# A transformer block on one core: the end of attention re-laid, batch 1's inverses on ScalarE's queue

### What does this kernel compute?

```python
def attention(x):                      # w_attn, w_proj, adapter_wte, gating
    q, k, v = split(x @ w_attn.T); q, k = rope(q), rope(k)
    y = softmax(causal(q @ k.T / sqrt(16))) @ v
    y = y + gating * softmax(q @ ak.T / sqrt(512)) @ av     # 10 adapter tokens
    return merge_heads(y) @ w_proj.T
def ffn(x):                            # F = 1376
    return (silu(x @ W_gate.T) * (x @ W_up.T)) @ W_down.T
x = x + layernorm(attention(layernorm(x)))
x = x + layernorm(ffn(layernorm(x)))
```

### What was edited?

The last turn of the maxima moves behind the first spread, and the spreads and projects beside attention move to other slots. Pieces 2 and 3 get buffers `y_mid`, pieces 6 and 7 take `y_late`, so that their loads wait for nothing of pieces 0 and 1. Adapter additions, highs, divides and lows of pieces 0 to 3 move forward; of the twelve early weights, 8 to 11 are split by VectorE after the attention instead of in it. Three quarters of pieces 4 and 5 are loaded during the attention, and the rest after its last store. The last copy of batch 1's sums and the placing of its inverses go from SyncE's queue to ScalarE's.

```diff
@@ attention, SyncE
+            if n == NG - 2:
+                sp.wait_ge(pv, NU * (NG - 2))
+                tail.load_ya(sp, 1)
+                tail.load_y(sp, 2)
+                tail.load_y(sp, 3)
             if n == NG - 1:
...
                 tail.load_sums(sp, 1, H - HG)
-                for i in range(8, 12):
-                    tail.load_weights(sp, i)
-                tail.load_ya(sp, 3)
-                tail.load_y(sp, 3)
+                tail.load_y(sp, 5, range(CC - 1))
+                tail.load_weights(sp, 6)
+                tail.load_weights(sp, 7)
...
             if n == NG - 2:
-                sp.wait_ge(pv, NU * (NG - 2))
-                tail.load_ya(sp, 1)
-                for i in range(4, 8):
-                    tail.load_weights(sp, i)
+                tail.load_weights(sp, 4)
+                tail.load_weights(sp, 5)
                 tail.load_ya(sp, 2)
-                tail.load_y(sp, 2)
+                tail.load_ya(sp, 3)
+                tail.load_y(sp, 4, range(CC - 1))
...
         tail.load_ya(sp, 4)
+        tail.load_ya(sp, 5)
+        for i in range(8, 10):
+            tail.load_weights(sp, i)
         store_y(NG - 1, 1)
-        tail.copy_sums(sp, y_sb, 1)
@@ attention, GpSimd
-                if (n, u) == (NG - 2, 8):
+                if (n, u) == (NG - 2, 3):
                     tail.add_adapter(pool, 0)
-                if (n, u) == (NG - 2, 10):
+                if (n, u) == (NG - 2, 9):
                     tail.add_adapter(pool, 1)
+                if (n, u) == (NG - 2, 11):
+                    tail.add_adapter(pool, 2)
...
-                    tail.add_adapter(pool, 2)
+                    tail.add_adapter(pool, 3)
...
-                if (n, u) == (NG - 1, 8):
-                    tail.add_adapter(pool, 3)
@@ attention, ScalarE
-        highs = {(NG - 2, 10): 0, (NG - 1, 0): 1, (NG - 1, 6): 2, (NG - 1, 10): 3}
+        highs = {(NG - 2, 9): 0, (NG - 2, 11): 1, (NG - 1, 2): 2, (NG - 1, 6): 3}
...
         take_y(NG - 1, 1)
+        act.wait_ge(y_ready, HB * NG)
+        tail.copy_sums(act, y_sb, 1)
@@ attention, VectorE
                 if entry == (NG - 1, "turn", 1):
                     join_far(NG - 1)
+                    tail.divide(dve, 0)
                 turned(g)
...
         weights(NG - 4, range(2))
-        tail.divide(dve, 0)
+        tail.divide(dve, 1)
         weights(NG - 4, range(2, 4))
-        tail.divide(dve, 1)
+        tail.low(dve, 0)
+        tail.divide(dve, 2)
         weights(NG - 3, range(4, 6))
-        tail.low(dve, 0)
-        weights(NG - 3, range(6, 8))
         tail.low(dve, 1)
         finish(0)
-        tail.divide(dve, 2)
-        weights(NG - 2, range(8, 10))
+        tail.divide(dve, 3)
+        tail.low(dve, 2)
         finish(1)
-        tail.low(dve, 2)
-        tail.divide(dve, 3)
-        weights(NG - 2, range(10, 12))
         tail.low(dve, 3)
+        weights(NG - 3, range(6, 8))
@@ attention, TensorE
+        def first_spread(pe, m, part):
+            pe.wait_ge(a_read, len(order) - 1)
+            tail.spread(pe, m, part)
+
+        def last_turn(pe, m, part):
+            turn(len(order) - 1)
+
         beside = {}
-        for step, m, slot, parts in ((tail.spread, 0, 2, 2), (tail.spread, 1, 6, 2), (tail.project, 0, 11, 4),
-                                     (tail.spread, 2, 15, 2), (tail.project, 1, 19, 4), (tail.spread, 3, 24, 2)):
+        for step, m, slot, parts in ((first_spread, 0, 1, 2), (last_turn, 0, 3, 1), (tail.spread, 1, 5, 2), (tail.spread, 2, 9, 2),
+                                     (tail.project, 0, 11, 4), (tail.spread, 3, 15, 2), (tail.project, 1, 19, 4)):
...
-                    if todo < len(order):
+                    if todo < len(order) - 1:
                         for_maxima(todo)
-                    elif todo - len(order) in beside:
-                        step, m, part = beside[todo - len(order)]
-                        if todo - len(order) == 2:
-                            pe.wait_ge(a_read, len(order))
+                    elif todo - len(order) + 1 in beside:
+                        step, m, part = beside[todo - len(order) + 1]
                         step(pe, m, part)
@@ buffers and loads
+        self.y_mid = nc.alloc_sbuf_tensor_at("y_mid", [P, 2, CC, W], F32, offset=start["x"] + 8 * CC * W)
...
-        return (self.y_late if m in (NPB, NPB + 1) else self.y)[:, m % 2]
+        return {1: self.y_mid, 3: self.y_late}.get(m // 2, self.y)[:, m % 2]
...
-        if m in (2, 3):
-            sp.wait_ge(self.y_low, m - 1)
-        elif m >= NPB + 2:
-            sp.wait_ge(self.y_low, m - 3)
+        if m in (NPB, NPB + 1):
+            sp.wait_ge(self.y_low, m - NPB + 1)
@@ behind attention, SyncE
-        tail.load_y(sp, 4)
-        tail.load_y(sp, 5)
+        tail.load_y(sp, 4, (CC - 1,))
+        tail.load_y(sp, 5, (CC - 1,))
...
         tail.load_y(sp, 6)
-        tail.load_ya(sp, 5)
-        tail.place_inverses(sp, 1)
         tail.load_y(sp, 7)
-        for i in range(EARLY_WEIGHTS, EARLY_WEIGHTS + 4):
-            tail.load_weights(sp, i)
+        tail.load_weights(sp, 10)
+        tail.load_weights(sp, 11)
...
+            if m == NPB:
+                for i in range(EARLY_WEIGHTS, EARLY_WEIGHTS + 4):
+                    tail.load_weights(sp, i)
@@ behind attention, ScalarE
+        tail.place_inverses(act, 1)
@@ behind attention, VectorE
         tail.invert(dve, 1)
         finish(2)
+        weights(8)
         tail.divide(dve, 4)
         tail.divide(dve, 5)
         tail.f_stats(dve, 0)
         tail.low(dve, 4)
+        for i in range(9, EARLY_WEIGHTS):
+            weights(i)
         finish(3)
         tail.low(dve, 5)
```

More of the change, by code:

```diff
@@ L1104, in y_of, with load_y @@
     def y_of(self, m):
-        return (self.y_late if m in (NPB, NPB + 1) else self.y)[:, m % 2]
-    def load_y(self, sp, m):
+        return {1: self.y_mid, 3: self.y_late}.get(m // 2, self.y)[:, m % 2]
+    def load_y(self, sp, m, parts=range(CC)):
         b, at = m // NPB, slice(m % NPB * W, (m % NPB + 1) * W)
-        if m in (2, 3):
-            sp.wait_ge(self.y_low, m - 1)
-        elif m >= NPB + 2:
-            sp.wait_ge(self.y_low, m - 3)
-        for c in range(CC):
+        if m in (NPB, NPB + 1):
+            sp.wait_ge(self.y_low, m - NPB + 1)
+        for c in parts:
             heads_c = slice(b * H + c * (H // CC), b * H + (c + 1) * (H // CC))
@@ L1150, in load_sums, with copy_sums, place_inverses @@
             sp.dma_start(self.sums[k * H:k * H + heads, b], src[k]).then_inc(self.sums_in, 16)
-    def copy_sums(self, sp, y_sb, c):
+    def copy_sums(self, engine, y_sb, c):
         for k in range(2):
             row = (2 * c + k) * H + H - HG
-            sp.dma_start(self.sums[row:row + HG, B - 1], y_sb[D:P:32, c, k * W:(k + 1) * W]).then_inc(self.sums_in, 16)
-    def place_inverses(self, sp, b):
-        sp.wait_ge(self.inverse, b + 1)
+            engine.dma_start(self.sums[row:row + HG, B - 1], y_sb[D:P:32, c, k * W:(k + 1) * W]).then_inc(self.sums_in, 16)
+    def place_inverses(self, engine, b):
+        engine.wait_ge(self.inverse, b + 1)
         for k in range(NPB):
-            sp.dma_start(self.inv[0:H, (b * NPB + k) * W:(b * NPB + k + 1) * W], self.sums[k * H:(k + 1) * H, b])\
+            engine.dma_start(self.inv[0:H, (b * NPB + k) * W:(b * NPB + k + 1) * W], self.sums[k * H:(k + 1) * H, b])\
                 .then_inc(self.inv_in, 16)
@@ L1343, in finish, with weights @@
             tail.residual_dve(dve, m)
+        def weights(i):
+            if i == 8:
+                att(dve, "products")
+            tail.weights_high(dve, i)
+            tail.weights_low(dve, i)
         tail.invert(dve, 1)
         finish(2)
+        weights(8)
         tail.divide(dve, 4)
```

### What does the profiler show before the change?

One profiled execution on the slowest core, in us unless ns is written; L12 is line 12 of the kernel. 1 busy time (PEld: TensorE's weight loads), 2 busy tenths in 40 slices (PEclk: granted clock), 3 DMA queues, 4 the chain that ended last, 5 costly groups with the idle time before them and its releaser, 6 DMA issues. The chain is left out here.

```text
span 1221.0 us, 18084 instructions
## 1 busy us (share of the span) xinstructions
PE 1113.5 (91%) x7020; PEld 758.8 (62%) x7020; DVE 713.0 (58%) x983; ACT 493.4 (40%) x1042; POOL 252.4 (21%) x251
## 2 busy tenths in 40 slices
PE   3999999898999999999799989389999999999996
PEld 1877778544555455545455434277787887887884
DVE  4756646767788877887677536277534324324113
ACT  3233232335777777777577635112421111111110
POOL 3625438201311111111011124143001001001001
PEclk9999999758999999999799778788999999999998
DMA  6356777553444444444444115544411101100100
GB/s 243 104 141 174 165 178 180 115 105 58 88 88 88 80 80 80 81 81 80 84 81 127 56 58 168 143 129 134 149 50 45 59 1 40 65 1 33 37 1 35
DMA packets 93869, 113.08 MB, mean 93 GB/s; under 512 B 26456, under 2 KB 54744, under 8 KB 93784
## 3 DMA queue, kind: packets, MB, share of 16 engines
q1 hardware_dynamic: 91928, 108.21, 34.9%
q10 hardware_dynamic: 1856, 3.71, 1.9%
HBM read 68.82 MB, written 42.21 MB: 91 GB/s over the span
## 5 line engine op out<-in xcount | busy, mean ns | idle before, releaser
L835 ACT ACTIVATE prob<-ps_s 128x512 f32<-128x512 f32 (+3 forms) x768 | 323.7, 496 | 194.6 <-PE ps_s L982 187.9
L857 DVE TENSOR_REDUCE neg<-ps_m 128x2 f32<-128x1024 f32 (+2 forms) x224 | 248.3, 1145 | 61.1 <-PE ps_m L947 38.6
L982 PE MATMUL ps_s<-q_op,k_op 50*128 50x512 f32 (+2 forms) x768 | 246.3, 457 | 18.6 <-ACT prob L835 14.0
L947 PE MATMUL ps_m<-k_op,q_op 48*128 48x512 f32 (+2 forms) x768 | 187.1, 423 | 15.5 <-DVE neg L857 12.6
L982 PEld LDWEIGHTS ps_s<-q_op,k_op 50*128 50x128 f32 x768 | 120.0, 196 | 123.3 <-ACT prob L835 59.9
L794 POOL TENSOR_SCALAR_AFFINE_SELECT prob<-prob 128x512 f32<-128x512 f32 x128 | 82.1, 642 | 433.8 <-ACT prob L835 433.7
L996 PE MATMUL ps_y<-prob,vg 128*17 128x512 f32 (+3 forms) x1536 | 158.7, 536 | 0.0
L1536 DVE TENSOR_TENSOR hf<-sl,ps_u 128x512 f32<-128x512 f32 (+1 forms) x44 | 30.2, 686 | 170.6 <-PE ps_u L78 153.4
L947 PEld LDWEIGHTS ps_m<-k_op,q_op 48*128 48x128 f32 x768 | 98.3, 201 | 34.0 <-DVE neg L857 25.6
L857 DVE TENSOR_REDUCE neg_far<-ps_m 128x4 f32<-128x512 f32 (+2 forms) x96 | 100.3, 1048 | 30.9 <-PE ps_m L952 29.3
L1601 PE MATMUL ps_d<-w_high,wp_high 128*128 128x512 f32 (+1 forms) x352 | 115.2, 390 | 1.1 <-DVE wp_high L1538 1.1
(11 more groups left out here) (168 smaller groups left out, 1702.8 us busy)
## 6 DMA issues: line engine op xcount, KB each, us to landing
y_heads<-y_sb SPq DMA_DIRECT2D x32, 256.0 KB, 2.0
raw<-in_w_ffn SPq DMA_DIRECT2D x31, 256.0 KB, 3.5
k_op<-k_parts SPq DMA_DIRECT2D x28, 256.0 KB, 4.5
q_op<-q_parts SPq DMA_DIRECT2D x56, 128.0 KB, 5.1
v_groups<-v_out SPq DMA_DIRECT2D x16, 272.0 KB, 4.4
x<-in_x SPq DMA_DIRECT2D x4, 1024.0 KB, 8.0
q_parts<-part_h SPq DMA_DIRECT2D x16, 256.0 KB, 2.9
q_parts<-part_l SPq DMA_DIRECT2D x16, 256.0 KB, 2.9
```

What stands on the lines that cost most here:

```text
L835: act.activation(prob[:, v % NPROB, h, unit_cols(u)], ps_s[:, y % NS, unit_cols(u)], ACT.Exp, scale=D ** -0.5).then_inc(s_exp, 1)
L857: nc.vector.tensor_reduce(to[:, :, pairs[0]:pairs[-1] + 1, i - TT * c], scores, axis=AX.X, op=ALU.max, negate=True).then_inc(a_read, 1)
L947: last = nc.tensor.matmul(ps_m[:, g % 2, s, base:base + wide], q_op[buf][r, c, pair, (i - TT * c) * P:(i - TT * c + 1) * P], k_op[buf][r, ...
L982: nc.tensor.matmul(ps_s[:, y % NS, lo:BLK], k_op[buf][r, pair, j * P:(j + 1) * P], q_op[buf][r, c, pair, lo:BLK], start=True, stop=True)\
```

### How long did it take before?

| what | value |
|---|---|
| median of 3 runs | 1,222.85 us (1,222.13 to 1,223.36) |
| the profiled execution: time, span | 1,222.75 us, 1,221.0 us |
| PE, DVE, ACT, POOL busy | 91%, 58%, 40%, 21% of the span |
| mean granted TensorE clock | 0.938 |
| PE busy, 730 to 775 us | 41.08 of 45.00 us |
| PE busy, 775 to 793 us | 0.44 of 18.00 us |
| PE busy, 793 to 852 us | 54.13 of 59.00 us |

### Did it help?

Faster: a run takes 1.1% less time than it did.

The changed kernel takes 1,210.62 us (median of 4 runs, 1,199.92 to 1,214.15), the kernel before 1,223.11 us (1,222.13 to 1,225.30). The ratio is 0.9892 with an interval of 0.9852 to 0.9933: faster by 1.1%, some 12.5 us. The profiled execution took 1,207.33 us with a span of 1,205.6 us, 15.4 us less than the span before.

A forecast was written before the change was run, and what follows sets the result against it. TensorE was taken to bound this stretch wherever it is not waiting, the end following its waits. 12 us (inverses) + 6 (attention) - 3 (weights 9 to 11) = 15 us less, giving 1,208 us, range 1,200 to 1,215.

The forecast's parts named there:

- The inverses' wait: TensorE's 17.56 us hole behind the attention: inverses issued from ScalarE land at 780.5 instead of 792.9, about 12 us saved.
- The landing: Behind the attention: inverses issued from 774.8 to 778.2 land some 2.3 us later, like the sums, at 780.5.
- The attention's end: Waits in attention for y_l (4.57 us) and the turn (1.6 us): 4 to 6 us removed, perhaps 1 to 2 of slow clock.
- The gaps: In attention, project(0) stood 4.57 us for y_l and the turn 1.6 us for joined maxima; 4 to 6 us removed.
- The price of the clock: In attention, granted clock 0.70 from 700 to 730; fewer gaps save perhaps 1 to 2 us of slow clock.
- The tail: Behind the attention: weights 9 to 11 on VectorE stand before finish(3) and low(5), 3.4 us back, 3 in the sum.
- The wait that the forecast had in mind: Behind the attention, project(5) waits on low(5) behind weights 9 to 11 on VectorE: 3.4 us back.
- The feared stalls: In attention, a longer chain of waits stalls exponentials and masks over 15 us, eating the gain: 1,226 us; slower 0.03.

### Why was the prediction nearly right, and its terms were not?

The forecast was 1,208 us between 1,200 and 1,215, that is 15 us less; measured were 1,210.62 us, 12.5 us less. The main cause is a pair of gains. TensorE's wait for batch 1's inverses behind the attention fell from 17.56 to 8.59 us. And the end of the attention (its last two groups of heads) took 78.1 us instead of 91.3: TensorE's idle time in it fell from 11.9 to 7.9 us, and its busy time, for the same 418 matmul records, from 79.4 to 70.2, since the first of these groups ran at a mean granted clock of 1.00 and not of 0.73 (18 us at 0.53 and 10 us at 0.52 are gone). The last group gave a part back, with 0.78 after and 0.87 before. Either part shows alone: the inverses moved to ScalarE's queue in the kernel before gave 1,214.4 us (ratio 0.9933, 0.9906 to 0.9960), the late turn alone 1,219.2 us (0.9948, 0.9917 to 0.9979). That the sum came out so near is luck in part: the two gains together were larger than forecast, and a drift ahead of them that no term held took some of it away.

**The inverses' wait, forecast at 12 us less: 9.0 measured.** That they would be issued right after the reciprocal was right (765.91, the reciprocal ending at 765.88). The landing was mis-sized. The forecast added 2.3 us to the end of the issue, from the small copy of the sums; that copy's own rows give 1.16 us from the end of its issue and 2.24 from its start. Measured were 5.72 us from the end of the inverses' issue to TensorE's start (5.8 is the median of the four, each from its own issue), because the change also brings x_first (a load of 1,024 KB for the feed-forward) and the y_late transfers (eight of 128 KB, the heads of pieces 6 and 7) to the same moment. With these held back until the inverses had landed, one transfer took 1.9 us to land, the wait was 3.06 us and the kernel took 1,202.3 us (0.9828, 0.9783 to 0.9874). In the kernel before with the inverses on ScalarE's queue, where x_first still came later, they landed in 2.6 us beside eight y_late transfers. Over all eight traces, the six with x_first issued ahead of the inverses needed 5.3 to 7.1 us from the end of their issue to TensorE's start, the other two 3.5 and 1.4; so x_first is the likelier brake, though it was never held alone. The Trainium skill, page "DMA: Bandwidth & Descriptors", section "Issuing engines are not separate DMA queues", says that transfers run on the same 16 DMA engines and interleave, whoever issued them. The trace agrees: another queue moved the issue to 0.03 us behind the reciprocal, while the DMA engines were 69% busy with the rest and the landing took 5.8 us.

**The attention's end, forecast at 4 to 6 us and 1 to 2 of slow clock: 4.05 and 9.2 measured, 13.25 in all.** The gaps were sized rightly (a stop of 1.6 us ahead of the turn and one of 4.6 ahead of the first projection; none and 1.8 after). The price of the clock was not: in the kernel before a stop of 1.62 us stood ahead of 18 us at 0.53, in which TensorE was busy 17.70 us, so that its waits show nothing. The gain is larger than the scatter: two traces with the old attention took 91.3 and 89.0 us for its end, three with the new one 78.1, 79.5 and 75.4. Putting only the turn back in the changed kernel brought the stop and 17 us at 0.53 back, and the stretch from 78.1 to 84.5 us; taking only the turn into the kernel before gave 91.3 to 85.9. The turn's share of the 13 is thus 5.4 to 6.5 us by these pairs, and 3 to 9 with the scatter. In all three traces with the stop ahead of the turn the clock fell behind it (to half for 17, 17 and some 10 us); in the four traces of the new order without it, it stayed at 1.00 up to the stop ahead of the first projection. A stop is not all that goes with half clock, though: with the late turn in the kernel before, 6 us at 0.52 came behind waits of at most 0.5 us, and what lowered the clock there is not known. The rest of the gain goes with the earlier spreads, the own buffers and the order on the other engines, which were not taken apart further; a trial that meant to lengthen the second stop alone lengthened it by only 0.5 us and left that open. The Trainium skill, page "TensorE: Matmul & The Clock Gate", section "Part 1: The HAM clock gate", tells of exactly two clock levels, 1.2 and 2.4 GHz; the rows near 0.5 and 1.00 agree.

**The tail, forecast at 3 us back for weights 9 to 11: 1.5 measured.** From the start of the spreads to the last x1 store's issue it was 56.31 us before and 57.83 after. The wait that the forecast had in mind is there: with the three splits ahead of it on VectorE, project(5) waited 2.74 us for its low part, and in the kernel before not at all.

```profile
797.39 0.80 PE L1286 MATMUL ps_o<-wp_high,y_h 128*128 128x512 f32 x1 [2.74 <-DVE y_l L1185]
```

That the net 1.5 us are the weights' doing is not shown: with ScalarE's queue alone, and no weights moved, the same stretch took 57.98 us. In the six traces whose wait for the inverses was under 12 us it took 57.4 to 58.0, in the two with 17 us 54.8 and 56.3.

**The feared stalls did not come.** The forecast's way to a slower time was over 15 us of stalled exponentials and masks. TensorE's waits for exponentials were 4.8 us in all before (676 to 775 us) and 4.9 after (676 to 764).

**Why not more.** The attention's end gained 13.25 us and the stretch behind it 7.43, 20.7 in all, but the span shrank by 15.4. The changed kernel reached the start of these stretches, up to where its TensorE work is still the old one, 4.72 us later. Eight traces reach this point between 674.23 and 684.85 us, the kernel before as the third earliest at 678.38, so this looks like scatter. Two of the four runs took 1,214 us at a mean clock of 0.939, the others 1,207.33 at 0.948 and 1,199.92 at 0.952. The two at 1,214 us were not traced, so in which stretch they lost it stays open.

### What carries over to other kernels?

A short stop of TensorE is to be priced with the granted clock behind it: here 1.6 us of waiting stood ahead of 10 to 17 us at half clock in three traces, and moving one small transpose behind work that was ready was worth some 5 to 6 us. When a transfer on the critical path goes to a free queue, see what the emptied queue then issues beside it: holding the large loads back by some 4 us was worth another 6 us in the stretch behind the attention. Cut the traces at the same instructions before and after, since a median can hide two gains and a drift.

### What did the runs show of the hardware that was not expected?

The clock stayed at 0.53 over 18 us in which TensorE was busy 98% of the time (17.70 of 18.00). The changed kernel has such a stretch too, in its last group. There the clock fell at 742.9 us, behind a wait of 0.45 us and ahead of one of 1.21:

```profile
742.00:757.00 15.00, 13.42 (x63) 4.05 (x54) 6.40 (x8) 7.93 (x17) 3.21 (x3) 0.54 0.59 193
```

The scatter of the times goes with the mean granted clock: from 0.952 to 0.939 the four runs of the changed kernel rise by 14.2 us, and 1,210 us times that difference, 0.013, is 15.7. And four transfers of 32 KB took 1.9 us to land with the large loads held back, 2.6 beside eight of 128 KB, and 5.8 when one of 1,024 KB was issued ahead of them as well.
